# Transformer layer with a mixture of experts on 8 cores: the drain of the attention loop reordered, a clearing moved to another engine

**Profiler page.** One profiled execution on the slowest core, in us unless ns is written; L12 is line 12 of the kernel. 1 busy time (PEld: TensorE's weight loads), 2 busy tenths in 40 slices (PEclk: granted clock), 3 DMA queues, 4 the chain that ended last, 5 costly groups with the idle time before them and its releaser, 6 DMA issues.

```text
span 168.8 us, 3265 instructions; the slowest of 8 cores (166.9 to 168.8 us)
## 1 busy us (share of the span) xinstructions
PE 159.3 (94%) x1224; PEld 93.7 (55%) x1224; DVE 126.3 (75%) x275; ACT 106.5 (63%) x205; POOL 34.4 (20%) x53
## 2 busy tenths in 40 slices
PE   6899999999989999899998789999999999999993
PEld 2443544444433343343453232569999888987892
DVE  1899999999998999999899951395298594233534
ACT  3253757999998999978979998143435335533420
POOL 8714649393104930010100100000000000000000
PEclk9999999999999999999999997899999999999999
DMA  3640204114233322314020000000000000100001
GB/s 98 143 114 2 77 22 167 52 50 123 87 86 109 97 60 70 93 51 112 2 66 4 6 0 0 4 0 2 0 4 0 0 0 0 66 0 0 0 4 62
DMA packets 8242, 7.75 MB, mean 46 GB/s; under 512 B 1793, under 2 KB 6337, under 8 KB 8162
## 3 DMA queue, kind: packets, MB, share of 16 engines
q1 hardware_dynamic: 7744, 6.54, 14.2%
q0 software_dynamic: 192, 0.92, 1.8%
q10 hardware_dynamic: 290, 0.07, 0.2%
HBM read 4.12 MB, written 0.52 MB: 28 GB/s over the span
## 4 chain that ended last, share of the span: by engine, by line
PE 79%; DVE 8%; DMA 5%; ACT 4%; issue 1%; SPq 1%; DVEq 0%; ACTq 0%
PE PS L710 17%; PE PS L848 16%; PE PS L684 15%; PE PS L733 5%; PE PS L734 4%; PE PS L735 4%; PE PS L668 4%; DMA WT<-in_WT 4%; DVE rowmax L1040 3%; PE PS L657 3%; PE PS L559 2%; ACT probs L918 2%; PE PS L740 2%; PE PS L554 2%; PE PS L565 1%
## 5 line engine op out<-in xcount | busy, mean ns | idle before, releaser
L1040 DVE TENSOR_REDUCE rowmax<-PS 128x2 f32<-128x1024 f32 x64 | 74.2, 1220 | 2.8 <-PE PS L668 2.3
L918 ACT ACTIVATE probs<-PS 128x512 f32<-128x512 f32 x128 | 67.6, 597 | 6.6 <-PE PS L684 5.6
L710 PE MATMUL PS<-probs,V 128*32 128x256 f32 (+1 forms) x456 | 40.3, 425 | 1.7 <-ACT full L933 1.7
L684 PE MATMUL PS<-Qst,Kst 32*128 32x512 f32 x128 | 34.9, 499 | 1.3 <-DMA Qst<-nm_lo 1.0
L988 ACT ACTIVATE probs<-PS,b 128x512 f32<-128x512 f32 x28 | 19.2, 688 | 21.9 <-PE PS L735 21.5
L668 PE MATMUL PS<-Kst,Qst 32*128 32x512 f32 x128 | 32.0, 494 | 0.3 <-DVE Qst L1161 0.3
L1125 DVE SCALAR_TENSOR_TENSOR x_in<-PS,weight,x_in 128x128 f32<-128x128 f32 x56 | 15.8, 345 | 19.5 <-PE PS L848 19.4
L684 PEld LDWEIGHTS PS<-Qst,Kst 32*128 32x128 f32 x128 | 15.7, 182 | 23.1 <-issue 12.9
L848 PEld LDWEIGHTS PS<-w,probs 128*128 128x128 f32 x224 | 26.8, 192 | 1.0
L848 PE MATMUL PS<-w,probs 128*128 128x128 f32 x224 | 27.0, 275 | 0.0
L710 PEld LDWEIGHTS PS<-probs,V 128*32 128x32 f32 x456 | 9.1, 108 | 16.3 <-ACT probs L918 11.6
(11 more groups left out here) (118 smaller groups left out, 140.2 us busy)
## 6 DMA issues: line engine op xcount, KB each, us to landing
w<-in_w SPq DMA_DIRECT2D x2, 512.0 KB, 5.8
w<-in_w SPq DMA_DIRECT2D x4, 256.0 KB, 3.4
Kst<-whole_hi SPq DMA_DIRECT2D x14, 64.0 KB, 2.1
Qst<-whole_hi SPq DMA_DIRECT2D x14, 64.0 KB, 2.1
x_in<-in_x SPq DMA_DIRECT2D x2, 256.0 KB, 5.2
Kst<-whole_lo SPq DMA_DIRECT2D x7, 64.0 KB, 2.1
Qst<-whole_lo SPq DMA_DIRECT2D x7, 64.0 KB, 2.1
WT<-in_WT SPq DMA_DIRECT2D x1, 256.0 KB, 6.4
```

What stands on the lines that cost most here:

```text
L684: pe.matmul(st_bank(J * w + i), Kst[b][rows, g, q * P:(q + 1) * P], Qst[b][rows, g, :], start=True, stop=True).then_inc(st_ready, 1)
L710: last = pe.matmul(ctx_bank[32 * j:32 * j + 32, queries], values[:, at:at + 32], probs[:, w % PROBS_RING, j, queries], start=first, stop=l ...
L918: act.activation(probs[:, w % PROBS_RING, B_HEADS[i], :], st_bank(n), ACT.Exp)\
L1040: dve.reduce_max(rowmax[k % 2][:, 2 * p:2 * p + 2, q], PS[:, 2 * p:2 * p + 2, :], AX_X).then_inc(max_taken, 1)
```

**Starting point.**

| | us |
|---|---|
| median of 3 runs (lowest, highest) | 170.06 (169.87, 187.67) |
| the profiled execution, its own time | 171.01 |
| its span on the slowest core, core 5 | 168.8 |
| spans of cores 0 to 7 | 167.2, 167.4, 168.6, 167.5, 167.0, 168.8, 166.9, 167.5 |
| mean granted TensorE clock of cores 0 to 7 | 1.0, 1.0, 0.99, 1.0, 1.0, 0.988, 1.0, 1.0 |
| busy on core 5: TensorE, VectorE, ScalarE, GpSimd | 159.3, 126.3, 106.5, 34.4 |

**Computes.**

```python
x = L0_attn_x
xn = layernorm(x)
Q, K, V = (lora_linear(xn, ...) for each)            # 16 heads of 8
scores = Q K^T / sqrt(8) + slope_h * (k_pos - q_pos)
attn = softmax(scores) @ V
x = x + xn + rezero * lora_linear(attn, Wo, bo, Ao, Bo)
xf = layernorm(x)
probs = softmax(xf @ gate_w + gate_b)
gates, idx = top_k(probs, 2)
h = relu(xf @ w1[e] + b1[e]); y = h @ w2[e] + b2[e]  # for all 8 experts
out = x + sum over e of weight[e] * y[e]             # weight: the two gates, else 0
```

**Patch.** In the drain (slots 33 to 39) a new function orders TensorE's work. In slot 34, step 26 is weighed ahead of the wait for the placement and of the scores of step 28. The weighings that follow are one step behind the scores and no longer two, so that step 31 is weighed in slot 38. The transposition `x2_0` comes after the slot's weighing, and `gate0` moves from slot 35 to slot 36, between scores and weighing. The hidden layer of slots 37 and 38 comes ahead of the weighing. VectorE copies `x2_0` out of PSUM once and splits the copy in SBUF, where it read PSUM three times before, the plain copy last. The clearing of `beats` moves from VectorE to GpSimd.

```diff
@@ -96,7 +96,7 @@
 def small_in_slot(t):
 
     names = {-1: ["xn0"], 2: ["v0"], 3: ["xn1"], 5: ["v1"], 25: ["ctx0_0"], 26: ["ctx0_1"], 27: ["attn0"],
-             29: ["out0"], 34: ["x2_0"], 35: ["gate0"]}.get(t, [])
+             29: ["out0"], 34: ["x2_0"], 36: ["gate0"]}.get(t, [])
     if t >= QT and t % QT == 0 and t // QT <= STEPS // QT:
         names = [f"max{t // QT - 1}"] + names
     return names
@@ -288,6 +288,7 @@
         added = sem("added")
         w1_split = sem("w1_split")
         x_split = sem("x_split")
+        beats_clear = sem("beats_clear")
         logits_ready, exps_ready, weight_ready = sem("logits_ready"), sem("exps_ready"), sem("weight_ready")
         hidden_ready, early_h_ready, h_ready = sem("hidden_ready"), sem("early_h_ready"), sem("h_ready")
         y_ready, y_added = sem("y_ready"), sem("y_added")
@@ -512,6 +513,7 @@
             negmax_rest(1)
             residual(0)
             residual(1)
+            pool.memset(beats[:, :, :, :], 0.0).then_inc(beats_clear, 1)
             for k in range(2, STEPS // QT):
                 negmax_rest(k)
                 if k == 3:
@@ -785,24 +787,44 @@
                 if n == XN1_SIDE:
                     pass_small("xn1")
 
+            def drain_slot(t):
+                w = t - LAG
+                if w % QT == 0 and w < STEPS:
+
+                    weigh_whole(w - 2)
+                    pe.wait_ge(negmax_placed[w // QT % 2], 32 * (w // QT // 2 + 1))
+                for i in range(J if w < STEPS else 0):
+                    score_t(w, i)
+                for name in small_in_slot(t):
+                    if name.startswith("gate"):
+                        pass_small(name)
+                if t in EARLY_IN_SLOT:
+                    hidden(EARLY_IN_SLOT[t])
+                if t == STEPS + 1:
+                    weigh_whole(w - 2)
+                elif w <= STEPS:
+                    weigh_whole(w - 1)
+                for name in small_in_slot(t):
+                    if name.startswith("x2"):
+                        pass_small(name)
+
             for t in range(SLOTS):
                 w = t - LAG
                 b_step = 0 <= w < STEPS
                 names = small_in_slot(t)
 
-                if b_step and w % QT == 0:
+                if t <= STEPS and b_step and w % QT == 0:
                     k = w // QT
                     if k == 0:
                         ring_free(0)
                     pe.wait_ge(negmax_placed[k % 2], 32 * (k // 2 + 1))
+                if t > STEPS:
+                    drain_slot(t)
+                    continue
                 for side in range(2):
-                    if t <= STEPS:
-                        if b_step:
-                            score_t(w, 2 * side)
-                            score_t(w, 2 * side + 1)
-                    elif side == 0 and b_step:
-                        for i in range(J):
-                            score_t(w, i)
+                    if b_step:
+                        score_t(w, 2 * side)
+                        score_t(w, 2 * side + 1)
                     if t < STEPS:
                         if t % QT == 0 and side == 0:
                             group_built(pe, t // QT)
@@ -816,13 +838,9 @@
                     if side == 0 and names and names[0].startswith("max"):
                         pass_small(names.pop(0))
                     fill_side(2 * t + side)
-                if t > STEPS:
-                    weigh_whole(w - 2)
                 if t >= LAG:
                     for name in names:
                         pass_small(name)
-                if t in EARLY_IN_SLOT:
-                    hidden(EARLY_IN_SLOT[t])
 
 
             def expert_out(n):
@@ -1063,13 +1081,9 @@
                 dve.tensor_tensor(x_lo[b], xnT[b][:, :], x_hi[b].bitcast(F32), ALU.subtract).then_inc(x_split, 1)
 
             def take_x2(b):
-
-                turned = small_of(f"x2_{b}")
                 dve.wait_ge(small_filled, small_before(f"x2_{b}") + 1)
-                dve.tensor_copy(x_hi[b], turned).then_inc(x_split, 1)
-                dve.wait_ge(x_split, 2 * b + 1)
-                dve.tensor_tensor(x_lo[b], turned, x_hi[b].bitcast(F32), ALU.subtract).then_inc(x_split, 1)
-                dve.tensor_copy(xnT[b][:, :], turned).then_inc(small_emptied, 1)
+                dve.tensor_copy(xnT[b][:, :], small_of(f"x2_{b}")).then_inc(small_emptied, 1)
+                split_x(b)
 
             def early_relu(n):
                 for m in range(FC * n, FC * (n + 1)):
@@ -1092,6 +1106,7 @@
             def gate_weights(b):
 
                 dve.wait_ge(exps_ready, b + 1)
+                dve.wait_ge(beats_clear, 1)
                 p = gates[:, 1, :, :]
                 link(dve.reduce_sum(tiny[:, 1, :], gates[:, 0, :, :], AX_X))
                 link(dve.reciprocal(tiny[:, 2, :], tiny[:, 1, :]))
@@ -1176,12 +1191,11 @@
                 if t < STEPS:
                     take_max(t, 1)
                 if t == 32:
-                    link(dve.memset(beats[:, :, :, :], 0.0))
                     token_scales(X1[0])
                     normalise(X1[0], xn[0], 0)
                 if t == 34:
                     take_x2(0)
-                if t == 35:
+                if t == 36:
                     gate_logits(0)
                 if t in EARLY_IN_SLOT:
                     early_relu(EARLY_IN_SLOT[t])
```

**Estimate beforehand.** TensorE was taken to bound the kernel, in the drain too. Two waits removed, less new costs, gave 1.05 + 0.68 - 0.2 - 0.1 = 1.4 us less; forecast 168.5 us, between 167.4 and 169.7.

**After the run.** Faster: a run takes 0.74% less time than it did.

| | before | after |
|---|---|---|
| median, us (runs; lowest, highest) | 171.43 (20; 169.73, 187.67) | 169.85 (20; 169.23, 182.36) |
| ratio after to before, 95% interval | | 0.9926 (0.9900 to 0.9952) |
| the profiled execution, its own time | 171.01 | 169.56 |
| its span on the slowest core | 168.8 (core 5) | 167.4 (core 3) |
| span of a core at full clock, median of all executions compared | 167.2 (104 cores) | 165.8 (74 cores) |

The kernel is faster by 0.74%, about 1.27 us, clear of its interval and within 2%. The spans of before in those rows come from 19 of the 22 executions that ran with the first group of experiments.

What follows compares the result with a forecast made beforehand.

Steps and rivals of the forecast that it cites:

- 1.4 us less on every core: In the drain, TensorE's two waits filled or removed: 1.05 + 0.68 - 0.2 - 0.1 = 1.4 us less.
- The new wait ahead of the weighing of step 27: In the drain, weighing 27 waits for step 27's exponentials, six tiles into ScalarE's chain, at about 96.9: 0.2 us lost.
- The 0.1 us that the sum takes off last: Final deduction in the drain's sum 1.05 + 0.68 - 0.2 - 0.1 = 1.4 us, stated without a place.
- later steps find their exponentials made: Later drain steps have exponentials ready, since 2.0 us of ScalarE per step fits under the TensorE work.
- a fall of the clock: Halved clock elsewhere in the drain, on a core without one in the timed runs: 1.7 us more, about 170.4 us.
- The second gap's end: Before the gate, 0.68 us goes: x2's plain copy comes first, and scores and a weighing (1.5 us) precede the gate.
- The clearing: Taking it from VectorE is off the path: normalised tiles end at 97.3, ahead of the transposition's new place.
- The clock: Core 5's drop to 0.50 at 104 to 106, about 1.7 us, may be prevented by fuller work; little counted.

**Why the time fell by 1.27 us, and where the prediction went wrong.**

The main cause: TensorE bounds the drain, the stretch behind the last fresh scores of the attention, and it stood still there twice, 1.05 us for the placement of the last maxima and 0.68 us for the copy of x2 that the gate reads. The change puts work that had to be done anyway into both. The drain became 1.58 us shorter on a core at full clock (15.59 to 14.01 us), and such cores ended 1.4 us earlier (167.2 to 165.8 us). The order of the weighings alone gave 0.70 us and a ratio of 0.9965; the gate and the copy alone gave 0.79 us and a ratio of 0.9948. When both waits were filled with matmuls of no use and nothing was moved, the ratio was 0.9998. Behind the drain both kernels take the same time, 57.5 us on every core of the two profiles. So the 0.1 to 0.2 us between the drain's 1.58 us and the spans' 1.4 us would lie ahead of it; its start differs by up to 1.2 us between cores at full clock (93.75 to 94.92 us), and what set it was not found.

Point by point:

- "1.4 us less on every core", as 1.05 for the first wait and 0.68 for the second, less 0.2 and 0.1: close. It was 1.58 us in the drain and 1.4 us in the spans. Measured by starts, the wait for the placement gave 1.00 us, one weighing, and the wait ahead of the gate 0.74 us. The new wait ahead of the weighing of step 27 was 0.20 us, as forecast.
- The 0.1 us that the sum takes off last has no source in the prediction, and nothing in the drain cost it. The transposition of x2 did come 0.3 us later, but the gate had 1.3 us in hand. That "later steps find their exponentials made" was not quite so either: the scores of step 30 lost 0.22 us to them. But before, the scores of step 31 lost as much, so it cancels.
- The predicted time, 168.5 us in a range of 167.4 to 169.7, was too low: 169.85 us was measured. The step that failed is the starting point, and with it the place of the clock in the sum. I took 170.06 us, the median of three runs (187.67, 169.87 and 170.06 us), and counted a fall of the clock as an extra on top of it (170.06 - 1.4 + 1.7 = 170.4). But twenty runs of the same kernel, these three among them, had a median of 171.43 us, and 22 more 170.95. Of those 22 every one had a core whose clock had fallen, and none took less than 170.48 us. The kernel with both waits filled, as long as before otherwise, took 169.65 us in its one execution without such a core. So 169.87 and 170.06 us were most likely executions without a fall; the clocks of those two are not on record. After the change at least one core of every execution had a fall, which costs 1.3 us: 170.06 - 1.4 + 1.3 is about 170.0, near the 169.85 measured. The forecast change, 1.56 us, stands against 1.27 us measured (0.8 to 1.7 by the interval). The warning stood in the profiled execution, 171.01 us.
- The second gap's end was put down to the plain copy of x2 coming first, and to the scores and the weighing ahead of the gate. The later gate is enough: with three reads of x2 again and the gate still a slot later the drain was 14.08 us, 0.07 more than with both. Whether the single copy alone is enough no run shows, though the rows say so: it would have been ready 0.6 us ahead of the gate's old place. With the single copy, and the gate a slot earlier and ahead of that slot's weighing, the gate waited 0.35 us and the drain was 14.57 us. What the later gate does beside is to bring the scores of step 30 ahead of it, and they are what ScalarE waits for: with the gate ahead of them ScalarE stood still for 0.77 us, with the gate behind them it ran on, after a stop of 0.15 us four tiles earlier.
- The clearing was said to be off the path, and it was: 14.02 us with it back on VectorE.
- The clock: I gave a little for the chance that fuller work would keep it up, and it didn't. A lower mean clock (under 0.995) showed in 48 of 152 cores before and in 38 of 112 after, about a third in both, and in every one of the 19 and 14 executions they come from. The place matters more. In the profiles, the clock fell in the drain only on core 5 of before and on core 4 of the kernel with the weighings alone reordered, both with the wait ahead of the gate still there; that is too few to call it a cause. All other single falls of this size lie near 10 us, long ahead of the change, such as core 3 of the profile after (columns: stretch, length, busy us of TensorE, weight loads, VectorE, ScalarE and GpSimd, granted clock, DMA share, GB/s):

```profile
8.00:10.00 2.00, 1.43 (x8) 0.74 (x6) 1.20 (x3) 0.60 (x1) 0.15 (x1) 0.95 1.13 211
10.00:12.00 2.00, 1.64 (x2) 0.84 (x3) 1.86 (x13) 0.00 (x0) 0.00 (x0) 0.50 0.27 79
```

A core that has such a fall ends 1.2 to 1.3 us later (168.4 against 167.2 before, 167.1 against 165.8 after). On core 3 it moved the drain's start to 95.89 us and left its length at 14.02 us. With eight cores one nearly always has it, so the metric, the slowest core, carries it in both kernels, and the change takes its 1.3 us from underneath.

**What to carry to other kernels.**

When the bounding engine waits in order for a transfer, look for work behind the wait whose inputs are already there, and check when they are: here one weighing of 1.0 us fitted into 1.05 us because its exponentials had been made 0.3 us before. Such a wait is worth what useful work moves into it; filling it with busy work gave a ratio of 0.9998. Where two engines feed each other, put small side jobs behind the work that the other engine waits for: the same 1.0 us job, the gate, placed one slot earlier cost 0.56 us of the 1.58 us, 0.42 us of it by its own wait for a copy and the rest because ScalarE ran dry. And before a forecast in absolute time, see how many runs stand behind the baseline, and whether they hold what nearly every run has: the change was right within 0.3 us and the baseline off by over 1 us.

**What the runs showed of the hardware.**

The granted clock of TensorE fell to 0.50, its lower level of 1.2 GHz, near 10 us on one to three cores of every profile, while others with the same program stayed at 1.00. On core 3 of the kernel after it fell at about 9.8 us, inside a wait of 0.93 us for VectorE. That wait is not what tells the cores apart: core 4 of the same execution and core 2 of before waited only 0.24 us at that place and lost their clock, and core 1 of before waited the same 0.24 us and kept it. The Trainium skill, "TensorE: Matmul & The Clock Gate", Part 1, describes a gate with these two levels that idleness lowers and work raises; the rows agree on the levels. In the drain the clock fell on core 5 of before behind waits of 1.05 and 0.68 us and not on core 1, behind the same waits.

VectorE copied 128x512 fp32 to fp32r in 0.69 us with its source in PSUM (before) and in 0.43 us with its source in SBUF (after), but the subtraction of two tensors took 0.69 us either way. By the Trainium skill, "VectorE: DVE Perf Modes", section "Why PSUM operands drop a tier", the faster mode for one source needs both SBUF read ports, and PSUM has one; the trace agrees, with 0.43 against 0.69 us. That makes a single read of PSUM and a split in SBUF shorter on VectorE (1.88 us from 98.70 to 100.58 on core 1, where three reads took 2.02 us from 98.43 to 100.45 on core 5 of before), which gained next to nothing here (0.07 us of the drain with the gate late), as VectorE had time.
